# The down projection of a routed expert layer: one fp32 product over 128 rows, 64 of them zero, in place of two fp32r products

### What is the reference?

```python
x = x + _L0_xattn_ref(_layernorm(x, axis=-1), ctx_512, ctx_512)
h = _layernorm(x, axis=-1)
probs = jax.nn.softmax(jnp.dot(h, router_w.T), axis=-1)
top_vals, top_idx = lax.top_k(probs, 8)
top_vals = top_vals / jnp.sum(top_vals, axis=-1, keepdims=True)
comb = jnp.zeros((T, E), h.dtype).at[jnp.arange(T)[:, None], top_idx].add(top_vals)
def body(acc, xs):                      # over the 64 experts
    wgu, wd, w_e = xs                   # (128, 256), (256, 64), (T,)
    g, u = jnp.split(jnp.dot(h, wgu.T), 2, axis=-1)
    eo = jnp.dot(jax.nn.silu(g) * u, wd.T)
    return (acc + eo * w_e[:, None], None)
return x + expert_out + shared          # shared: sigmoid-gated expert for all tokens
```

### What was edited?

The down weights are loaded once, into 64 partitions of an fp32 tile, and GpSimd writes zeros to the other 64 before its first scatter. The conversions in routing by ScalarE and VectorE, their two input buffers and the waits of the loads on them are gone. In the experts stage VectorE copies the transposed hidden values once, 64 rows, to an fp32 tile whose other 64 rows are zero, and TensorE multiplies with one fp32 product of 256 columns.

```diff
-            w_dn=sb("w_dn", [P, E, C], F32R),
+            w_dn=sb("w_dn", [P, E, C]),
...
             def down_rows(c):
-                if c >= 2:
-                    sp.wait_ge(*dve_dn.past(c - 2, "low"))
-                sp.dma_start(dn_in[c % 2][:, :, :], down[:, c * EC:(c + 1) * EC]).then_inc(dn_loaded[c % 2], 16)
+                sp.dma_start(w_dn[0:I, c * EC:(c + 1) * EC, :], down[:, c * EC:(c + 1) * EC]).then_inc(dn_loaded, 16)
...
-                for n in chunks[s]:
-                    act.wait_ge(dn_loaded[n % 2], n // 2 * 16 + 16)
-                    nc.scalar.copy(w_dn[:, n * EC:(n + 1) * EC, :], dn_in[n % 2][:, :, :]).then_inc(*act_dn.up("high"))
...
-                for n in chunks[s]:
-                    dve.wait_ge(*act_dn.past(n, "high"))
-                    rest = w_dn[I:P, n * EC:(n + 1) * EC, :]
-                    dve.tensor_tensor(rest, dn_in[n % 2][I:P, :, :], rest.bitcast(F32), ALU.subtract
-                                      ).then_inc(*dve_dn.up("low"))
...
+            for n in range(4):
+                pool.memset(w_dn[I:P, n * E // 4:(n + 1) * E // 4, :], 0.0).then_inc(dn_clear, 1)
+            pool.wait_ge(dn_clear, 4)
...
-                    pe.wait_ge(*dve_t.past(s - 4, "low"))
+                    pe.wait_ge(*dve_t.past(s - 4, "copy"))
...
-                    pe.matmul(ps_o[b][:, :], hid_hi[b][:, :], w, start=True, stop=False)
-                    pe.matmul(ps_o[b][:, :], hid_lo[b][:, :], w, start=False, stop=True).then_inc(*pe_o.up("o"))
+                    pe.matmul(ps_o[b][:, :], hid_t[b][:, :], w, start=True, stop=True).then_inc(*pe_o.up("o"))
...
-                    dve.tensor_copy(hid_hi[1 - b][:, :], ps_h[1 - b][:, :]).then_inc(*dve_t.up("high"))
+                    dve.tensor_copy(hid_t[1 - b][0:I, :], ps_h[1 - b][0:I, :]).then_inc(*dve_t.up("copy"))
...
-                if live(s, 3, TILES):
-                    dve.wait_ge(*dve_t.past(s - 3, "high"))
-                    dve.tensor_tensor(hid_lo[1 - b][:, :], ps_h[1 - b][:, :], hid_hi[1 - b][:, :].bitcast(F32),
-                                      ALU.subtract).then_inc(*dve_t.up("low"))
...
-        down=np.concatenate([w["down_proj"].transpose(2, 0, 1)] * 2),
+        down=w["down_proj"].transpose(2, 0, 1),
```

More of the change, by code:

```diff
@@ L147, in route @@
         vals = [sb(f"vals{u}", [P, 2, 4, 32]) for u in range(2)]
-        dn_in = [sb(f"dn_in{u}", [P, EC, C]) for u in range(2)]
         q_tok = sb("q_tok", [P, G, P])
@@ L215, in route @@
         val_in = [sem(f"val_in{u}") for u in range(2)]
-        dn_loaded = [sem(f"dn_loaded{u}") for u in range(2)]
+        dn_loaded = sem("dn_loaded")
+        dn_clear = sem("dn_clear")
         gu_loaded = sem("gu_loaded")
@@ L251, in route @@
         dve_p = Steps(sem("dve_p"), "placed", "top", "pos", "shared")
-        act_dn = Steps(sem("act_dn"), "high")
-        dve_dn = Steps(sem("dve_dn"), "low")
         pe_tab = Steps(sem("pe_tab"), "count", "ends", "row", "expert")
@@ L305, in _ @@
             sp.wait_ge(gu_loaded, T * 16)
+            sp.wait_ge(dn_loaded, T * 16)
         @block.scalar
@@ L774, in experts @@
         hid = [sb(f"hid{u}", [P, 2, I]) for u in range(2)]
-        hid_hi = [sb(f"hid_hi{u}", [P, P], F32R) for u in range(2)]
-        hid_lo = [sb(f"hid_lo{u}", [P, P], F32R) for u in range(2)]
+        hid_t = [sb(f"hid_t{u}", [P, P]) for u in range(2)]
         made = [sb(f"made{u}", [P, C]) for u in range(U)]
@@ L788, in experts @@
         passed = sem("passed")
+        cleared = sem("cleared")
         loaded = [sem(f"loaded{u}") for u in range(U)]
@@ L796, in experts @@
         pe_h = Steps(sem("pe_h"), "h")
-        dve_t = Steps(sem("dve_t"), "high", "low")
+        dve_t = Steps(sem("dve_t"), "copy")
         pe_o = Steps(sem("pe_o"), "o")
@@ L850, in step @@
                     if later(s, 5):
-                        pe.wait_ge(*dve_t.past(s - 5, "low"))
+                        pe.wait_ge(*dve_t.past(s - 5, "copy"))
                     pe.transpose(ps_h[1 - b][:, :], hid[1 - b][:, :, :], ident[:, :]).then_inc(*pe_h.up("h"))
@@ L904, in _ @@
         def _(dve):
+            for u in range(2):
+                dve.memset(hid_t[u][I:P, :], 0.0).then_inc(cleared, 1)
+            dve.wait_ge(cleared, 2)
             def step(s, u):
```

### What did one profiled run look like?

The page is one execution under the profiler, slowest core; times in us unless marked ns, Lnnn a source line. Parts: engine busy times, 40 slices in busy tenths (PEclk is TensorE's granted clock), DMA queues, the critical chain, the costliest instruction groups (busy, mean ns, idle before and its releaser), DMA issues. The chain is left out here.

```text
span 581.0 us, 15349 instructions
## 1 busy us (share of the span) xinstructions
PE 446.3 (77%) x2918; PEld 331.7 (57%) x2919; DVE 353.4 (61%) x1706; ACT 321.7 (55%) x986; POOL 319.9 (55%) x346
## 2 busy tenths in 40 slices
PE   3668898896989744219889999999989989805886
PEld 1334443453444322109878898888888988803665
DVE  3565576566476644516667777777777777703565
ACT  2345556555446443307667677777776767603553
POOL 4001577577467655724677777777777777740000
PEclk9898899899889966558899999999999999956999
DMA  9123689869656644426666766666666654108995
GB/s 281 71 92 99 215 279 342 272 226 307 199 177 210 214 145 149 139 82 194 177 186 176 210 189 204 183 190 194 186 191 188 192 161 114 39 0 285 377 415 225
DMA packets 72641, 112.93 MB, mean 194 GB/s; under 512 B 13002, under 2 KB 56218, under 8 KB 72608
## 3 DMA queue, kind: packets, MB, share of 16 engines
q1 hardware_dynamic: 53360, 74.21, 42.4%
q0 software_dynamic: 15360, 34.66, 16.3%
q10 hardware_dynamic: 3888, 3.67, 1.9%
HBM read 66.85 MB, written 54.00 MB: 208 GB/s over the span
## 5 line engine op out<-in xcount | busy, mean ns | idle before, releaser
L809 POOL DMA_INDIRECT results<-experts_made,experts_goes x192 | 187.4, 976 | 76.9 <-DVE experts_junk L914 33.8
L747 POOL DMA_INDIRECT lists<-route_row,route_pos x128 | 126.4, 987 | 118.1 <-DVE acc L637 48.8
L866 PE MATMUL experts_ps_gu<-w_gu,experts_rows_t 128*128 x768 | 126.0, 287 | 0.2
L866 PEld LDWEIGHTS experts_ps_gu<-w_gu,experts_rows_t 128*128 128x128 f32 x768 | 101.9, 193 | 5.6 <-issue 1.4
L888 ACT COPY experts_rows_t<-experts_ps_t 128x256 f32<-128x256 f32 x192 | 71.8, 374 | 40.2 <-PE experts_ps_t L858 40.1
L899 ACT COPY experts_made<-experts_ps_o 128x256 f32<-128x256 f32 x192 | 71.5, 372 | 26.7 <-PE experts_ps_o L876 18.1
L858 PE MATMUL experts_ps_t<-ident,experts_rows 128*128 128x128 f32 x384 | 75.3, 279 | 12.6 <-DMA experts_rows<-lists 12.6
L430 PE MATMUL route_ps_s<-route_keys,route_q_t 128*128 128x512 f32 x128 | 73.3, 702 | 10.8 <-issue 6.4
L875 PE MATMUL experts_ps_o<-w_dn,experts_hid_hi 128*128 x192 | 73.2, 381 | 7.4 <-DVE experts_hid_lo L920 6.4
L852 PE MATMUL experts_ps_h<-ident,experts_hid 128*128 128x128 f32 x192 | 53.5, 279 | 12.7 <-DVE experts_hid L926 7.8
L926 DVE TENSOR_TENSOR experts_hid<-experts_silu,experts_ps_gu 128x128 f32<-128x128 f32 x192 | 54.0, 281 | 12.9 <-ACT experts_silu L893 9.0
(11 more groups left out here) (136 smaller groups left out, 623.4 us busy)
## 6 DMA issues: line engine op xcount, KB each, us to landing
experts_rows<-lists SPq DMA_DIRECT2D x192, 136.0 KB
got<-results SPq DMA_DIRECT2D x32, 512.0 KB, 6.9
lists<-route_filler SPq DMA_DIRECT2D x8, 1088.0 KB
route_dn_in<-in_down SPq DMA_DIRECT2D x16, 512.0 KB, 4.1
w_gu<-in_gate_up SPq DMA_DIRECT2D x16, 512.0 KB
results<-experts_made,experts_goes POOLq DMA_INDIRECT x192
route_keys<-in_keys SPq DMA_DIRECT2D x64, 32.0 KB
route_vals<-in_vals SPq DMA_DIRECT2D x16, 128.0 KB, 2.3
```

The lines of the kernel that those rows point to most:

```text
L747: pool.indirect_dma_start(out=lists, out_offset=bass.IndirectOffsetOnAxis(ap=pos[u][:, j:j + 1], axis=0), in_=row[u][:, :], in_offset=None ...
L809: pool.indirect_dma_start(out=results, out_offset=bass.IndirectOffsetOnAxis(ap=goes[u][:, 0:1], axis=0), in_=made[u][:, :], in_offset=None ...
L866: mm = pe.matmul(ps_gu[1 - b][:, :], rows_t[1 - b][:, c, :], w_gu_flat[:, bass.ds(e + c * P if c else e, P)], start=c == 0, stop=c == CH - 1)
```

### What were the times without the change?

| What | us |
|---|---|
| Median of 3 runs (lowest, highest) | 578.78 (575.3, 581.05) |
| The profiled execution's own time | 582.89 |
| Its span | 581.0 |
| Routing: indirect scatter of GpSimd (starts of the first and of the last round) | 56.15, 242.00 |
| Experts: first indirect store | 267.76 |
| Busy in 300 to 400 us, within the experts: TensorE, VectorE, ScalarE, GpSimd | 93.64, 72.82, 72.53, 76.25 |
| Busy in 50 to 150 us, within routing: the same | 84.27, 62.79, 53.67, 62.76 |
| Combine: 20 fp32 passes of 128x128 by 256 columns on TensorE (560.99 on) | 4.76 |
| GpSimd memset of 128x512 fp32 | 0.53 |

### What happened to the run time?

Run time went down by 4.8%.

| | us, median (lowest, highest) | runs |
|---|---|---|
| before | 578.12 (575.3, 581.05) | 4 |
| after | 551.89 (547.51, 554.16) | 4 |

The ratio of after to before is 0.9522, with a 95% interval of 0.9454 to 0.9590: 26.2 us less. The profiled execution of after took 554.16 us, with a span of 552.3 us.

What follows compares the result with a forecast made beforehand. Routing was taken as bound by the chain through ScalarE and VectorE to GpSimd's scatters, the experts by GpSimd at 1.28 us a tile. 28 + 6 - 2 = 32 us less gave 547 us, between 539 and 558.

Steps and rivals of the forecast that it cites:

- one term too large: Routing, first to last round of scatters: the chunks hold about 28 us beyond 15 plain intervals, nearly all on the path.
- one too small: Start of routing: three chunks ahead of the first scatter give some 6 us, less 2 us for what the zeroing disturbs.
- a sum that is not what they cost: Routing: each of 16 chunks costs ScalarE 1.04 us and then VectorE 1.22 us, one behind the other.
- The step that was mis-sized: Routing, between scatter rounds: 185.85 us against 157.3 for 15 plain intervals, so about 28 us held by the chunks.
- both terms: Routing: 28 us between the scatter rounds, and 6 less 2 us ahead of the first; 32 us less in all.
- TensorE's idle time: Experts stage: TensorE idles 0.24 us a tile before the down product, so 0.15 us more for the product fits.
- The rival: Experts stage: the longer product does not fit, 192 tiles take 0.2 us more each, 38 us, about 585 us; slower: 0.03.

### Why the forecast held

The forecast was 547 us, from 539 to 558; measured were 551.89 us. It had the direction and the stage right, and the removed passes as the cause. It took one term too large and one too small, by errors that in part cancel, and it priced the passes by a sum that is not what they cost.

- **The main cause.** The kernel is 26.2 us faster because VectorE no longer goes over the 16 chunks of down weights in routing, and no longer waits for ScalarE's pass over each of them. With the new experts stage alone and both passes kept, the kernel took 579.01 us, against 578.42 before. With ScalarE's pass kept and VectorE's taken out it took 551.79 us, as fast as the full change. With the down weights still loaded twice and neither pass it took 553.98 us, so the bytes saved are not the cause.
- **What of the passes counted.** I priced a chunk as 1.04 us on ScalarE and then 1.22 on VectorE, with both engines on the path. ScalarE's own time was free: with its pass alone, VectorE's first use of the exponentials that follow it started without a wait (at 95.10 us of that trace). What counted was VectorE's queue, 1.21 us idle for ScalarE and then the pass. With both passes kept but no wait between them the kernel took 565.77 us, so some 13 us were the wait and some 14 the pass (16 and 11 by the ratios to the kernel before beside each). A plain interval between two of GpSimd's rounds of scatters, one round for each tile of tokens, is 10.48 us. With a chunk and no wait it was 11.26 us, and with the wait 12.38, or 13.71 where TensorE's granted clock fell to 0.88. So a chunk cost 0.8, 1.9 or 3.2 us, and not 2.26 each time. I had no term for the clock.
- **The step that was mis-sized.** I took all the time by which the 15 intervals from the first to the last round exceeded plain ones, 28 us, as held by the chunks. The trace after has 19.5 us less there (166.3 against 185.85), and 9 us stay. About 7 us of them are intervals lengthened by keys that land late while the lists are filled with zeros: TensorE waited 4.8 us for them, and 1.6 us of the rest lie in the interval with the longest wait, behind which the clock fell. The kernel before had 8.5 us of excess in two intervals with such waits, of 1.94 and 4.45 us, and I counted these intervals as the chunks' alone. With the weight loads moved out of the filling steps the rounds span 157.8 us, the waits are gone, and the kernel takes 545.39 us. The remaining 2 us are the intervals from 180.44 to 203.67, of 11.46 and 11.77 us, with the granted clock at 0.81 and then 0.50; no run changed the clock alone, so that it is their cause is not shown.
- **The start of routing.** I expected 6 us from the three chunks ahead of the first scatter, less 2 us for the zeroing. The first scatter starts 8.5 us earlier, 4.5 us more than that. So the sum of both terms, 32 us, came near the 28.7 us between the two profiled executions by some luck: the one was 8.5 us too large and the other 4.5 us too small. The zeroing took 13.91 us and ended at 21.3 us, and GpSimd then idled 26.27 us before its first scatter. In a kernel without it, which also loads twice the down weights, the first scatter starts at 46.06 us, against 47.61 and 46.59 in two kernels with it.
- **The experts stage.** I expected no change, since GpSimd's store of 0.98 us plus 0.30 us sets the pace at 1.28 us a tile, and an addition of at most 0.15 us on TensorE. The product takes 0.43 us of starts against 0.33, TensorE's tile is 1.21 us, and the stage took 246.4 us against 247.3. The 0.24 us that I called TensorE's idle time stands at a weight load, which overlaps the matmuls. The room shows in the starts: from the last four gate and up products to the down product it was 0.71 us before and 0.45 after. The Trainium skill, "FP8 and Floating Point Precision", section "TensorE Precision Notes", gives true FP32 as four passes through the array. The estimate by that page, 4 x 256 columns at 2.4 GHz, is 0.427 us; the trace agrees with 0.43.
- **The rival**, 0.2 us more for each tile and 585 us, did not come: 1.21 us of TensorE still fit under the 1.28 us of GpSimd. The room left is 0.07 us a tile; TensorE was busy 98.56 us of the 100 from 300 to 400 us, against 93.64 before.

Not settled: which of the weight loads make the keys late beside the fills. In both traces the waits over 0.5 us (1.94 and 4.45 before; 2.90, 0.84 and 0.90 after) are for keys issued behind a load of down weights, a load of gate and up weights and a fill. Behind the latter two alone no wait was over 0.2 us, but neither kind of weight load was moved by itself. Why the waits differ in length from kernel to kernel is open too.

### What carries over to other kernels?

A side job that stands in an engine's queue ahead of the next step's first instruction can cost its duration and also its wait for another engine. When a side job spans two engines, ask on which the next step's first instruction is queued: ScalarE's pass over the chunks was free, VectorE's cost some 14 us, and the wait between them some 13 more. Part of the cost can come from elsewhere: where VectorE's delay left TensorE idle for 1.92 us, its granted clock fell in some intervals, and these were 1.3 us longer than one with the same wait at full clock. When a gap is priced by comparing long intervals with short ones, look at each long one for another wait inside it, such as a DMA, before the whole excess is put down to one cause. Such a wait stays when the side job is gone and is then the next thing to remove: moving the weight loads away from the fills took the kernel from 551.89 to 545.39 us.

### What did the runs show of the hardware?

- Four memsets of 64x4096 fp32 on GpSimd, 3.51 us each, ran beside VectorE, TensorE and the loads from 7.4 to 21.3 us, and the first scatter behind them came no more than 1.6 us later than in a kernel without them.
- ScalarE's copy took 1.04 us for 64x1024 and for 128x1024 alike; half the partitions save nothing.
- TensorE waited 2.90 us for keys up to 84.70 us, with no matmul busy from 82.00 on. The granted clock was 1.00 in that time, 0.67 in 84.70 to 86.00 and 0.50 in 86.00 to 88.00. Four products with the keys took 3.32 us there and 1.98 us at 89.30. Waits of 0.9 and 1.94 us, and one of 2.65 us in the kernel with the new experts stage alone, left the clock of their interval at 1.00, so the length of the wait alone does not tell whether it falls.
- In one of the last intervals of routing (191.90 to 203.67), where TensorE was busy 6.88 of 11.77 us, its granted clock was 0.50, 1.2 GHz, and the interval 1.3 us longer than the plain one with 9.72 us of work at 1.00. The Trainium skill, "TensorE: Matmul & The Clock Gate", Part 1, gives two states of the clock gate, 1.2 and 2.4 GHz. The trace agrees for the interval at 0.81 (180.44 to 191.90), which is a mean of both: the clock was 0.50 in 182 to 184 us and 1.00 in 185 to 190.
